# Eight staging buffers in place of four for the rows of an adjacency matrix, the new four laid over later work areas

### What is the reference?

```python
def reference(x, adj, ...):
    h = relu(layernorm(x)); x = x + L0(h, h0, a, temp, adj)     # masked softmax attention, twice applied
    h = relu(layernorm(x)); x = x + L1(h, adj, adj, ...)        # filtered adjacency @ (tanh(h@W_proj+b) @ W_gcn)
    h = relu(layernorm(x)); x = x + L2(h, x2, adj, adj, ...)    # (adj @ x1) and (adj @ x2), three dense layers, merged
    h = relu(layernorm(x)); x = x + L3(h, input2, adj, a1, a2)  # masked softmax attention @ input2
    return x

# L0, the part that needs adj:
    e = leaky_relu(x @ a[:F] + (x @ a[F:]).T, 0.2)
    U = softmax(where(adj > 0, e, NEG_INF), axis=1)
    prop_u = U @ x
    ...
    pu = U @ feat
```

### What was edited?

The pieces rotate through eight buffers instead of four. Four are the tile STG as before; the other four are the tile BUF of 128x2048 float32. XIN, T4, WA, WB and ST32, which had tiles of their own, are now views of BUF. Their first load, `load_h(0)`, waits until every piece has been used. The small tile FT, which is written and stored during the x stage, moves from T4 to ST16. A load is issued when the piece eight places earlier has been used, and each buffer has its own semaphore. The order of the instructions is as before on every queue.

```diff
-        XIN = sb("XIN", [128, 3, 2, D])
+        BUF = sb("BUF", [128, 2048])
         EV = sb("EV", [128, 2 * RW])
-        T4 = sb("T4", [128, 4, D])
-        WA = sb("WA", [128, 2, D])
-        WB = sb("WB", [128, 2, D])
         ST16 = sb("ST16", [128, 2, 512], F16)
-        ST32 = sb("ST32", [128, 2, D])
...
+        XIN = BUF[:, 0:768].rearrange("p (k i d) -> p k i d", i=2, d=D)
+        T4 = BUF[:, 768:1280].rearrange("p (k d) -> p k d", d=D)
+        WA, WB, ST32 = (BUF[:, 1280 + 256 * k:1536 + 256 * k].rearrange("p (i d) -> p i d", d=D) for k in range(3))
+        piece = lambda q: STG[:, q % 8, :] if q % 8 < 4 else BUF[:, (q % 8 - 4) * 512:(q % 8 - 3) * 512]
...
-        FT = T4[0:T, 0, :]
+        FT = ST16[0:T].rearrange("p i c -> p (i c)").bitcast(F32)[:, 0:D]
...
-                if s * 16 + q >= 4:
-                    sp.wait_ge(sm("rows_used"), s * 16 + q - 3)
-                ld(STG[:, q % 4, :], adj[s * SW + it * D:s * SW + (it + 1) * D, c * 512:(c + 1) * 512], f"rows_in{q % 4}")
+                if s * 16 + q >= 8:
+                    sp.wait_ge(sm("rows_used"), s * 16 + q - 7)
+                ld(piece(q), adj[s * SW + it * D:s * SW + (it + 1) * D, c * 512:(c + 1) * 512], f"rows_in{q % 8}")
...
+            sp.wait_ge(sm("rows_used"), 16 * S)
             load_h(0)
             load_h(1)
             store_ax(S - 1)
...
-                    pe.wait_ge(sm(f"rows_in{q % 4}"), s * 64 + 16 * (q // 4 + 1))
-                    rows = STG[:, q % 4, :].bitcast(BF16).rearrange("p (c two) -> p c two", two=2)
+                    pe.wait_ge(sm(f"rows_in{q % 8}"), s * 32 + 16 * (q // 8 + 1))
+                    rows = piece(q).bitcast(BF16).rearrange("p (c two) -> p c two", two=2)
```

More of the change, by code:

```diff
@@ L88 @@
 SEMAPHORES = """
-y_in x2_in xin0 xin1 x_in vec_in w_in rows_in0 rows_in1 rows_in2 rows_in3 rows_used at_ready consts_made
+y_in x2_in xin0 xin1 x_in vec_in w_in rows_in0 rows_in1 rows_in2 rows_in3 rows_in4 rows_in5 rows_in6 rows_in7 rows_used at_ready consts_made
 ranges_made ranges_all scales_made rx_high rx_wide rx_ready var_made rstd_made h_made f1_done f1_ps f1t_made scores_made
```

### What did one profiled run look like?

How to read it: one execution, slowest core, us unless ns; L and a number is a source line. 1 busy time by engine, 2 the same in 40 slices (tenths; PEclk the granted TensorE clock), 3 DMA queues, 4 the chain that set the end, 5 groups by cost and what they waited for, 6 DMA issues and landing times. The chain is left out here.

```text
span 1433.6 us, 26764 instructions
## 1 busy us (share of the span) xinstructions
PE 1308.9 (91%) x10793; PEld 1039.7 (73%) x10793; DVE 927.2 (65%) x2957; ACT 488.8 (34%) x802; POOL 72.2 (5%) x94
## 2 busy tenths in 40 slices
PE   1889667999999999999999999999799999899996
PEld 0445333555588888888888888887587778788885
DVE  3889862879466666545354444442887777987874
ACT  2634333444122222246776763112233331000000
POOL 0200010000000000001001000110000000000000
PEclk9999897999999999999999999999999999999998
DMA  8677777777311100111111112112011100111110
GB/s 248 225 259 249 286 270 271 248 239 242 129 34 45 35 30 16 49 65 45 31 39 37 31 46 104 41 36 91 23 34 34 34 27 16 45 45 38 38 36 23
DMA packets 94095, 137.35 MB, mean 96 GB/s; under 512 B 10480, under 2 KB 53264, under 8 KB 92688
## 3 DMA queue, kind: packets, MB, share of 16 engines
q1 hardware_dynamic: 90432, 120.24, 25.6%
q0 software_dynamic: 1376, 15.03, 2.8%
q10 hardware_dynamic: 2160, 0.34, 0.1%
HBM read 108.01 MB, written 27.56 MB: 95 GB/s over the span
## 5 line engine op out<-in xcount | busy, mean ns | idle before, releaser
L1567 PE MATMUL ps<-RR,GH 128*128 128x264 f16 (+1 forms) x3072 | 687.6, 275 | 6.3 <-DVE GH L996 2.7
L1567 PE MATMUL ps<-RR,AT 128*128 128x264 f16 (+1 forms) x3072 | 687.6, 275 | 0.0
L1567 PEld LDWEIGHTS ps<-RR,GH 128*128 128x128 fp8e4 x3072 | 300.6, 98 | 49.9 <-issue 4.4
L1567 PEld LDWEIGHTS ps<-RR,AT 128*128 128x128 fp8e4 x3072 | 300.6, 98 | 43.5
L1549 PE MATMUL ps<-RR,AT 128*128 128x512 f16 x1024 | 249.0, 389 | 0.0
L1639 PE MATMUL ps<-RR,AT 128*128 128x256 f16 x2048 | 241.5, 274 | 0.4 <-DVE T L859 0.4
L1639 PEld LDWEIGHTS ps<-RR,AT 128*128 128x128 fp8e4 x2048 | 201.6, 98 | 31.7 <-issue 0.7
L1334 ACT ACTIVATE AT<-ps 128x1024 uint8<-128x1024 bf16 x128 | 130.5, 1024 | 190.5 <-PE ps L1525 190.5
L650 DVE TENSOR_SCALAR STG<-F1R,F2N 128x256 uint8<-128x256 f32 x640 | 174.8, 348 | 0.0
L1549 PEld LDWEIGHTS ps<-RR,AT 128*128 128x128 fp8e4 x1024 | 97.4, 100 | 97.8 <-issue 9.0
L1525 PE MATMUL ps<-IDB,STG 128*128 128x128 bf16 x1024 | 90.1, 228 | 81.2 <-DMA STG<-in_adj_dram 76.3
(11 more groups left out here) (213 smaller groups left out, 1004.1 us busy)
## 6 DMA issues: line engine op xcount, KB each, us to landing
STG<-in_adj_dram SPq DMA_DIRECT2D x256, 256.0 KB, 3.5
ra_s<-AT POOLq DMA_DIRECT2D x1, 4224.0 KB, 14.0
r_s<-AT POOLq DMA_DIRECT2D x1, 4224.0 KB, 23.0
RR<-r_s SPq DMA_DIRECT2D x2, 2112.0 KB, 8.1
ax_s<-EV SPq DMA_DIRECT2D x16, 256.0 KB, 3.8
RR<-ra_s POOLq DMA_DIRECT2D x1, 2112.0 KB, 12.9
RR<-ra_s SPq DMA_DIRECT2D x2, 1056.0 KB, 4.8
h_s<-AT POOLq DMA_DIRECT2D x1, 2048.0 KB, 8.5
```

The lines of the kernel that those rows point to most:

```text
L1567: ins = pe.matmul(ps[banks[it][g]][:, 0:width], left(s, jb, it) if g else GHf[:, s % 2, o:o + D], right[jb // 16][:, jb % 16, g * width:(g ...
```

### What were the times without the change?

| | |
|---|---|
| time, median of 3 runs | 1435.64 us (1435.4 to 1437.71) |
| the profiled execution | 1435.38 us, span 1433.6 us |
| PE busy | 1308.9 us (91%) |
| DVE busy | 927.2 us (65%) |
| ACT busy | 488.8 us (34%) |
| transposes of the pieces, L1525 | 1024, 90.1 us; 81.2 us idle before them, 76.3 us of it until a piece had landed (the first 23.5 us included) |
| products of the x stage, L1549 | 1024, 249.0 us, the first at 46.8 us, the last at 382.1 us |
| loads of pieces | 256 of 256 KB, 3.5 us from issue to landing |
| busy share of DMA, 22 to 365 us | 0.71 to 0.77 |
| the same, 400 to 520 us | 0.12 |

### What was predicted before the run?

TensorE, waiting for pieces not landed, was taken to pace the x stage; 9 us at the stores, 9 us of short waits and 2 us of lower clock sum to 20 us, giving 1416 us, range 1403 to 1427 us.

### Did it help?

The kernel now needs 1.5% less time.

| | before | after |
|---|---|---|
| time, median | 1435.84 us (1435.4 to 1437.71, 4 runs) | 1413.8 us (1413.75 to 1416.53, 4 runs) |
| ratio | | 0.9849, 95% interval 0.9832 to 0.9866 |
| span of the profiled execution | 1433.6 us | 1412.0 us |
| PE busy | 1308.9 us | 1302.8 us |
| last drain of the x stage | 382.96 us | 360.66 us |

The change made the kernel 22 us faster, and all of it lies ahead of the last drain of the x stage: that drain comes 22.3 us earlier, and what follows it takes 0.7 us more.

A forecast was written before the change was run, and what follows sets the result against it.

The forecast's parts named there:

- Its picture of the stage: x stage, up to 384 us: TensorE paces it, held up by pieces not landed; later stages only move earlier as a block.
- waits before 147 us are hardly worth anything: Before strip 5: TensorE would wait for VectorE instead of for pieces, so these 16.4 us of waits were given nothing.
- Short waits: After 147 us in the x stage: waits of 1 us or less, a matter of latency, vanish nearly whole, 9 us.
- Stock behind the stores: Behind two 4.2 MB stores: four more pieces at about 1.1 us each give 4.4 us per store, 9 us in all.
- the stores cause the long waits: After 147 us: about 27 us of waits lie just behind 4.2 MB stores, during which pieces hardly land.
- Work at the lower clock: After long waits in the x stage: about 2 us less work at the lower clock that follows them.
- more loads outstanding don't make pieces come faster during a store: During the 4.2 MB stores of 14.0 and 23.0 us: more outstanding loads don't speed the matrix; only the stock helps.
- The feared side: Start of x stage: loads compete with x, delaying VectorE and stores; 4 us lost, store stalls unchanged, 1439 us; slower 0.03.
- VectorE would not hold up the rest of the stage: Rest of the x stage: VectorE waits for products there, so its slack should cover the 20 us gain.

### Why was the prediction right, and where its terms were off?

The prediction gave 1416 us, 20 us less than before; 1413.8 us was measured. Its picture of the stage held, but of its four terms one was nearly twice too large (9 us for 4.8), one less than half of what was measured (2 us for 4.6), one close (9 us for 10.1), and one that it set at zero was 2.1 us.

**The cause of the gain: pieces are at hand when TensorE wants them, after 147 us.** TensorE paces the stage that reads the matrix, and with more loads outstanding it waits less for pieces that have not landed. With eight pieces ahead from strip 6 on and four before it, the kernel was 22.5 us faster than the kernel before on the same chip; with eight ahead for strips 0 to 5 alone it was 3.4 us faster. After 147 us TensorE waited 36.4 us for pieces before the change and 21.5 us after it, 14.9 of the 22.3 us by which the stage got shorter.

**That waits before 147 us are hardly worth anything** was said from a drain by VectorE at 146.17 us that let the next strip start at 146.65 us. This held in the main: those waits for pieces gave way to waits for VectorE of 3.6 and 3.3 us. But the prediction set their worth at exactly zero and called VectorE's program saturated. That step failed: VectorE itself waited 2.1 us for exponentials that ScalarE computes between copies of transposed pieces. With more pieces ahead those ran at 113.6 instead of 118.4 us, VectorE didn't wait, and strip 5 started 2.1 us sooner (144.56 us). In a trace with four ahead on the chip where the early part alone brought 3.4 us, this wait was 5.0 us; the two agree in direction, no more.

**Short waits, forecast 9 us.** The prediction took them for waits of 1 us or less; the longest was 1.22 us. The 17 of them after 147 us summed to 36.4 less the four long ones (7.89, 3.18, 8.45 and 6.75 us), which is 10.1 us. All are gone in the kernel after: right.

**Stock behind the stores, forecast 9 us: this term was mis-sized.** The four long waits, 26.3 us, became three of 21.5 us in all, so 4.8 us. The forecast gave each of the four added pieces 1.1 us at each of the two stores (a round of transposes and products for two pieces takes 2.17 us, from 150.58 to 152.75 us in the kernel after). At the first store this nearly came true: two more groups of products ran before the stall, and the long waits there fell from 11.1 to 7.25 us. At the second place, where 6.3 MB move on GpSimd's queue, they fell only from 15.2 to 14.2 us. The stalls don't simply end with the transfer either: at the first store TensorE's last wait ended 1.9 us after the store had landed before the change, and 4.4 us after it with eight buffers (162.12 and 157.7 us). The piece that it waited for there had been issued late, at 145.23 us, as its load stood for 3.8 us behind the store of a drained product in SyncE's queue. So seven pieces and not eight had landed, and as a group of products needs a pair, the seventh bought nothing: six pieces ahead, three whole pairs, was only 1.2 us slower than eight on one chip. This is read from the timelines; no run has the product store out of the way. Five ahead was 9.9 us slower; its trace has 7.6 us more of waits than that with eight, 5.8 us of them short ones that returned and 1.8 us long ones. What limits the second place stays open.

**That the stores cause the long waits** was argued from their place in time; the runs show it for the first. With that store cut to one thirty-second, the kernel with four buffers was 11.7 us faster and the one with eight 9.2 us (against the same kernel on another chip), and the stall was gone. For the place after 205 us it is argued from its timing only.

**Work at the lower clock, forecast 2 us: this term was mis-sized, and for the most part it is another one.** From strip 5 to the last drain PE was busy 4.6 us less (200.5 against 196.0 us, in 237.4 and 217.5 us). Little of it is the clock. After the long waits the first group of products ran at half of full speed and took 3.1 to 3.6 us instead of 1.89; before the change that happened three times in this stretch (PEclk 0.50 from 162.8 to 165.8, 216.7 to 219.9 and 228.9 to 232.2 us), and after it three times too (0.50 from 144.6 to 148.0, 162.2 to 165.0 and 224.5 to 227.8 us, the first of them behind the wait for VectorE). The first two places of the kernel before:

```profile
162.38 0.61 PE L1525 MATMUL ps<-IDB,STG 128*128 128x128 bf16 x4 [3.18 <-DMA STG<-in_adj_dram]
162.78 3.49 PE L1549 MATMUL ps<-RR,AT 128*128 128x512 f16 x8
...
166.55 1.89 PE L1549 MATMUL ps<-RR,AT 128*128 128x512 f16 x8
...
216.27 0.61 PE L1525 MATMUL ps<-IDB,STG 128*128 128x128 bf16 x4 [8.45 <-DMA STG<-in_adj_dram]
216.67 3.62 PE L1549 MATMUL ps<-RR,AT 128*128 128x512 f16 x8
```

What the groups in these stretches took beyond their usual time sums to 7.1 us before and 6.3 us after, by their rows in the timelines, so 0.8 us. The forecast's 2 us for it was the author's estimate, for which the prediction names no row. The missing term is the restart after a short wait: eight transposes that took 0.61 us in one piece took 0.39 and 0.40 us when split by a wait, here in the kernel before:

```profile
183.49 0.61 PE L1525 MATMUL ps<-IDB,STG 128*128 128x128 bf16 x8
...
185.67 0.39 PE L1525 MATMUL ps<-IDB,STG 128*128 128x128 bf16 x4
186.81 0.40 PE L1525 MATMUL ps<-IDB,STG 128*128 128x128 bf16 x4 [0.76 <-DMA STG<-in_adj_dram]
```

17 such waits at 0.18 us are 3.1 us, an estimate. The last 0.7 us of the 4.6 are not accounted for.

**The sum.** By the traces it is 2.1 + 10.1 + 4.8 + 4.6 = 21.6 us, of the 22.3 us by which the last drain came earlier; 0.7 us of that are not accounted for, and the work behind the drain took 0.7 us more, which gives the 21.6 us between the two spans (1433.6 and 1412.0 us). The forecast's sum was 0 + 9 + 9 + 2 = 20. It came near by luck in part, because the errors of its terms offset each other.

**That more loads outstanding don't make pieces come faster during a store** held. A piece issued between 146 and 166 us took 13.0 us to land with four and 11.9 to 13.3 us with eight, against 3.5 us in the median over all 256 pieces of the kernel before. From 150 to 154 us both traces are within the store. These are the queues in that stretch, before and then after (packets, MB, share of the 16 DMA engines); q0 carries the store, q1 the pieces:

```profile
q0 software_dynamic: 50, 1.69, 98.0%
q1 hardware_dynamic: 27, 0.06, 3.5%
```
```profile
q0 software_dynamic: 48, 1.62, 95.5%
q1 hardware_dynamic: 48, 0.10, 6.3%
```

In 4 us the pieces' queue moved 0.06 and 0.10 MB, less than half of one piece of 256 KB. The packets of the store are some 16 times larger, 34 KB against 2 KB.

With eight buffers the pieces' queue moved 48 packets beside the store's 48, with four 27 beside 50, so more loads outstanding did bring it more packets; at these sizes they were still 0.10 MB beside 1.62 MB. How the DMA engines share their time between the two queues was not shown.

**The feared side, a slower start** because loads run ahead and compete with the input x, did not come: the first transposes start at 23.61 us (23.51 before) and the long wait for a piece that follows ends at 33.49 us (33.50). VectorE's program and the first store were not delayed but 2.1 us early. That VectorE would not hold up the rest of the stage held as well: after 147 us TensorE has no wait for it.

### What carries over to other kernels?

When a stage waits for transfers, sort the waits before pricing more buffers: here four more buffers took all of the short ones that recur away (17 of at most 1.22 us, 10.1 us in all), together with the restart that each cost (0.18 us by the estimate above), two more took most (2.1 us in five left) and one more only a part (5.8 us in seven left); a long one can come from a competing transfer, as here behind the first store, whose queue took 98.0% of the DMA engines' time from 150 to 154 us. Added buffers shortened that stall little (11.1 to 7.25 us) and shrinking the transfer took it away; moving the transfer was not tried. Look also at what else stands in the queue that issues the loads: here a store that waited for another engine held up the loads behind it (3.8 us with eight pieces ahead, and not at that place with six). Waits ahead of the point where another engine's program releases the stage were worth little here (3.4 us, for eight pieces ahead in strips 0 to 5 alone): price them by what they delay that program, and look whether it waits for a product of the late data (2.1 us here). After two more buffers most was won here (six against eight: 1.2 us); try the small step first.

### What did the runs show of the hardware?

TensorE's products ran at half of full speed behind its long waits, for VectorE as for a piece: in the kernel after the first group took 3.18 us behind a wait of 3.25 us for VectorE (PEclk 0.50 from 87.3 to 89.9 us), 3.57 us behind one of 3.64 us, and 3.14 us behind one of 7.25 us for a piece, while in the kernel before the group behind the waits of 0.76 us (at 186.81 us) and of 1.22 us (at 199.63 us) took its usual 1.89 us (PEclk 1.00 from 187.1 to 188.7 and from 199.9 to 201.5 us). In the kernel after, behind the 3.64 us wait for VectorE, behind the 7.25 us wait and in the recovered stretch after it, the windows show (us, engines' busy time, PEclk as a share of full speed, DMA share, GB/s):

```profile
144.60:148.00 3.40, 3.40 (x9) 1.19 (x10) 3.23 (x21) 0.00 (x0) 0.87 (x2) 0.50 0.77 318
...
162.20:165.00 2.80, 2.80 (x10) 1.24 (x11) 2.80 (x1) 1.02 (x1) 0.00 (x0) 0.50 0.99 378
166.00:188.00 22.00, 22.00 (x164) 12.44 (x162) 19.32 (x9) 11.18 (x14) 0.00 (x0) 1.00 0.73 251
```

So the stall behind the first store, shortened and still long, saved little of the clock: the group behind it took 3.49 us before and 3.14 us after.

The kernel before had medians from 1435.8 to 1440.6 us on different chips, the kernel after 1413.8 and 1413.7 us on two of them. The gain is thus 22 to 27 us by the chip. The traces with four pieces ahead differ among themselves in the wait for the exponentials (2.1, 3.4 and 5.0 us); whether that is all of the spread wasn't shown.
